# Moving the first expert choice ahead, and placing low-half subtractions between the scatters, in a gated cross-attention and expert layer

## The edit

The first half's logits are now complete before the last attention projection; its first choice is drawn inside the last attention step and its second choice right behind it, before the residuals of the last two groups. Both halves' weights and lower expert numbers are computed on VectorE by one function. The first rank is placed between the gate and the up product of unit 0, and the second rank is spread over the six gate matmuls of unit 5. On GpSimd the scatters of a half are issued in pieces, with the statistics of the last two groups and four low halves (chunks 11, 13, 15, 17) between them; the three low halves that followed the scatters go to VectorE. One chunk less is cut wholly on VectorE in the attention, and ScalarE cuts its high half instead. The last group's attention product is placed inside unit 1, and the router and transposes of the last groups one unit later.

```diff
-BY_DVE = range(IN_A, IN_A + 5)
-LAST = range(CHUNKS - 3, CHUNKS)
+BY_DVE = range(IN_A, IN_A + 4)
+MID = tuple(BY_DVE.stop + 2 * i for i in range(4))
...
             rstd_second(NG - 2)
-            weigh_first()
-            weight_fields(0)
+            scatter(0, 2, 4)
             rstd_second(NG - 1)
-            scatter(0)
+            scatter(0, 4, 10)
+            cut_lo(pool, MID[0])
+            scatter(0, 10, 2 * HT)
+            cut_lo(pool, MID[1])
             weight_fields(1)
-            scatter(1)
-            for i in LAST:
-                cut_lo(pool, i)
+            scatter(1, 0, 6)
+            cut_lo(pool, MID[2])
+            scatter(1, 6, 12)
+            cut_lo(pool, MID[3])
+            scatter(1, 12, 2 * HT)
...
+                if t == NG - 1:
+                    after(v, "const_c", 7)
+                    read_logits(0)
+                    first_choice(0)
...
-            after(v, "const_c", 7)
-            read_logits(0)
+            second_choice(0)
+            weigh(0)
+            softmax_in(NG - 1)
+            slots(0, bank[7])
             residual(NG - 2)
             stats_second(NG - 2)
-            softmax_in(NG - 1)
             turn_h(NG - 3)
-            first_choice(0)
-            second_choice(0)
             softmax_out(NG - 1)
+            product(0)
...
+                    if n == 0 and c == 2:
+                        after(pe, "const_c", 2)
+                        rank_first(bank[7])
+                    if n == 1 and c == 2:
+                        after(pe, "eT", NG)
+                        matched(NG - 1)
...
+                if n == 5:
+                    after(pe, "picked", NH)
+                for i, (k, x_, y_) in enumerate(rest):
+                    ins = pe.matmul(gate[:], x_[:, k, fs], y_[:, k, gs], start=i == 0, stop=i == len(rest) - 1,
+                                    skip_group_check=True)
+                    if i == len(rest) - 1:
+                        ins.then_inc(s["gate_ps"], 1)
+                    if n == 5:
+                        if i == 0:
+                            rank_in_tile(1, bank[5])
+                        for j in range(3 * i, min(3 * i + 3, NT)):
+                            ins = rank_past(1, bank[5], j)
```

More of the change, by code:

```diff
@@ L191, in build @@
             xt_ps xt xp_ps xp sc_ps sc_in sc_max sc_exp eT_ps eT mt_ps s_inv coef resid stats2 mean2 pre2 pow2 rstd2 h_ready
-            hT_ps ht_h ht_l lg_ps lg_read rt picked rank_ps placed wts wts_second low_second w_sign w_tanh fields slots t_expm scattered pads tb tiles_known
+            hT_ps ht_h ht_l lg_ps lg_read rt picked rank_ps placed wts low_expert w_sign w_tanh fields slots t_expm scattered pads tb tiles_known
             chunk_h chunk_lp chunk_lv gate_ps up_ps chunk_hv sil prod act_h act_l dn_ps dn_added
@@ L227, in by_pool @@
         def by_pool(i):
-            return i < IN_A or i in LAST
+            return i < IN_A or i in MID
         def chunks_at(slot_):
@@ L354, in _ @@
             pool.memset(pad_rows[:, D + 1:ROW], 0.0).then_inc(s["const_r"], 3)
[L356 to L371, removed]
             def weight_fields(h):
@@ L380, in weight_fields, with scatter @@
                     .then_inc(s["fields"], 1)
[L382 to L388, removed]
+            def scatter(h, n0, n1):
+                if n0 == 0:
+                    after(pool, "h_ready", HT * (h + 1))
+                    after(pool, "fields", 2 * (h + 1))
+                    after(pool, "low_expert", h + 1)
+                    after(pool, "const_r", 6)
+                    after(pool, "slots", h + 1)
+                for n in range(n0, n1):
                     k, i = n % 2, n // 2
@@ L405, in _ @@
                 done += chunks_at(t)
+            weight_fields(0)
+            scatter(0, 0, 2)
             rstd_second(NG - 2)
-            weigh_first()
-            weight_fields(0)
+            scatter(0, 2, 4)
             rstd_second(NG - 1)
-            scatter(0)
+            scatter(0, 4, 10)
+            cut_lo(pool, MID[0])
+            scatter(0, 10, 2 * HT)
+            cut_lo(pool, MID[1])
             weight_fields(1)
-            scatter(1)
-            for i in LAST:
-                cut_lo(pool, i)
+            scatter(1, 0, 6)
[3 more added lines that the diff above has]
+            scatter(1, 12, 2 * HT)
             for t in range(N_TILES):
@@ L496, in weight_tanh @@
                 sl = slice(HT * h, HT * h + HT)
-                after(a, "wts" if h == 0 else "wts_second", 5 if h == 0 else 3)
-                after(a, "fields", 1)
+                after(a, "wts", 3 * (h + 1))
                 a.activation(wsm[:, 3, sl], wsm[:, 2, sl], ACT.Tanh).then_inc(s["w_tanh"], 1)
@@ L520, in _ @@
             turn_h(NG - 3)
+            weight_tanh(0)
             softmax_exp(NG - 1)
@@ L525, in _ @@
             norm_second(NG - 2)
-            turn_h(NG - 2)
-            weight_tanh(0)
             silu(1)
             silu_hi(0)
+            turn_h(NG - 2)
+            silu_hi(1)
             norm_second(NG - 1)
             silu(2)
-            silu_hi(1)
             turn_h(NG - 1)
@@ L540, in _ @@
                 silu(n)
-                for i in range(i, min(i + 2, CHUNKS)):
-                    cut_hi(i)
-                i = min(i + 1, CHUNKS)
+                more = 3 if n == 4 else 2
+                for j in range(i, i + more):
+                    cut_hi(j)
+                i += more
                 silu_hi(n)
@@ L710, in second_choice, with weigh @@
                 TT(pick[:, sl, :], oh[:, 0], oh[:, 1], ALU.add).then_inc(s["picked"], 1)
[L712 to L718, removed]
+            def weigh(h):
+                sl = slice(HT * h, HT * h + HT)
+                after(v, "picked", h + 1)
+                TT(wsm[:, 0, sl], idx[:, 0, sl], idx[:, 1, sl], ALU.is_lt).then_inc(s["wts"], 1)
+                TT(wsm[:, 1, sl], mx[:, 0, sl], mx[:, 1, sl], ALU.subtract).then_inc(s["wts"], 1)
+                TT(hrows[:, sl, D + 1], idx[:, 0, sl], idx[:, 1, sl], ALU.min).then_inc(s["low_expert"], 1)
+                after(v, "wts", 3 * h + 2)
                 STT(out=wsm[:, 2, sl], in0=wsm[:, 0, sl], scalar=-0.5, in1=wsm[:, 1, sl], op0=ALU.add, op1=ALU.mult)\
-                    .then_inc(s["wts_second"], 1)
+                    .then_inc(s["wts"], 1)
             def slots(h, ps):
@@ L732, in cut_later @@
             def cut_later(u):
-                mine = range(BY_DVE.stop, LAST.start)
+                mine = [i for i in range(BY_DVE.stop, CHUNKS) if i not in MID]
                 first = sum(m for w, m in LATER.items() if w < u)
@@ L756, in _ @@
                     stats_first(2 * t + 3)
-                if 0 <= t - 3:
+                if 0 <= t - 3 < len(BY_DVE):
                     cut_both(BY_DVE[t - 3])
+                if t == NG - 1:
+                    after(v, "const_c", 7)
+                    read_logits(0)
+                    first_choice(0)
                 if 0 <= t - 1:
@@ L762, in _ @@
                     turn_h(t - 3)
-            after(v, "const_c", 7)
-            read_logits(0)
+            second_choice(0)
+            weigh(0)
+            softmax_in(NG - 1)
+            slots(0, bank[7])
             residual(NG - 2)
             stats_second(NG - 2)
-            softmax_in(NG - 1)
             turn_h(NG - 3)
-            first_choice(0)
-            second_choice(0)
             softmax_out(NG - 1)
+            product(0)
             residual(NG - 1)
             stats_second(NG - 1)
-            slots(0, bank[7])
-            turn_h(NG - 2)
-            product(0)
             product_lo(0)
             product(1)
+            turn_h(NG - 2)
             product_lo(1)
+            product(2)
             turn_h(NG - 1)
-            product(2)
             product_lo(2)
@@ L792, in _ @@
             cut_later(3)
-            weigh_second()
+            weigh(1)
             product(4)
@@ L1010, in router, with rank_in_tile @@
                 ins.then_inc(s["lg_ps"], 1)
-            def rank(h, ps):
-                after(pe, "picked", h + 1)
-                last = h == NH - 1
+            def rank_in_tile(h, ps):
                 here_ = HT * h
@@ L1018, in rank, with rank_past, rank_first @@
                           start=True, stop=False, skip_group_check=True)
[L1019 to L1024, removed]
+            def rank_past(h, ps, j):
+                t0, t1 = max(0, j + 1 - HT * h), HT + 1 if h == NH - 1 else HT
+                return pe.matmul(ps[:, t0 * E:t1 * E].rearrange("p (t e) -> p t e", e=E), ones[:],
+                                 bc_mid(pick[:, j, :], t1 - t0), start=False, stop=t1 == t0 + 1, skip_group_check=True)
+            def rank_first(ps):
+                after(pe, "picked", 1)
+                rank_in_tile(0, ps)
+                for j in range(HT - 1):
+                    ins = rank_past(0, ps, j)
                 ins.then_inc(s["rank_ps"], 1)
@@ L1041, in gate_up_down @@
```

(25 more changed lines are left out.)

## The program it belongs to

```python
x = x + tanh(g_xattn) * xattn(layernorm(x), ctx, mask, W, b)      # x: 2 x 1024 x 256, ctx: 2 x 77 x 256
x = x + tanh(g_ffn) * ffn(layernorm(x), ...)

def ffn(h):
    logits = h @ w_router                        # 8 experts
    top_logits, top_idx = top_k(logits, 2)
    scores = softmax(top_logits)
    moe = sum over the 2 chosen e: score * (silu(proj) * gate) @ fc2_w[e],  proj, gate = split(h @ fc1_w[e])
    shared = silu(h @ gate_w) * (h @ up_w) @ down_w      # inner size 512
    return moe + shared
```

## The kernel as it stood

| what | before |
|---|---|
| time, median of 3 runs | 259.99 us (259.25 to 261.15) |
| the profiled execution's own time | 261.08 us |
| its span in the trace | 259.4 us |
| TensorE (PE) busy | 229.9 us, 89% |
| VectorE (DVE) busy | 163.8 us, 63% |
| ScalarE (ACT) busy | 127.0 us, 49% |
| GpSimd (POOL) busy | 119.1 us, 46% |
| the 32 scatters, L390 | 32.0 us, 1000 ns each |
| mean granted clock of TensorE | 0.959 |

### Profiler output for the unedited kernel

How to read it: one execution, slowest core, us unless ns; L and a number is a source line. 1 busy time by engine, 2 the same in 40 slices (tenths; PEclk the granted TensorE clock), 3 DMA queues, 4 the chain that set the end, 5 groups by cost and what they waited for, 6 DMA issues and landing times.

```text
span 259.4 us, 5162 instructions
## 1 busy us (share of the span) xinstructions
PE 229.9 (89%) x1373; PEld 197.5 (76%) x1373; DVE 163.8 (63%) x506; ACT 127.0 (49%) x309; POOL 119.1 (46%) x172
## 2 busy tenths in 40 slices
PE   7688999999993599359989999999999999999981
PEld 7577788898882387148878888888888888887871
DVE  1558877687644353429997756565666656574875
ACT  2256777775520360035532656566565656564320
POOL 1968987545877277710240133434343433434400
PEclk9999999999997599858999999999999999999999
DMA  6999900000222124322400243343434332019855
GB/s 178 273 406 406 384 10 3 0 0 3 82 104 103 44 82 144 124 102 68 125 18 21 61 128 101 106 113 94 115 86 122 92 104 83 24 45 299 253 214 226
DMA packets 18115, 32.05 MB, mean 124 GB/s; under 512 B 3030, under 2 KB 9307, under 8 KB 18088
## 3 DMA queue, kind: packets, MB, share of 16 engines
q1 hardware_dynamic: 14160, 22.42, 27.2%
q0 software_dynamic: 3408, 8.46, 8.7%
q10 hardware_dynamic: 520, 0.84, 0.9%
HBM read 19.95 MB, written 12.67 MB: 126 GB/s over the span
## 4 chain that ended last, share of the span: by engine, by line
PE 66%; DVE 13%; issue 9%; ACT 5%; another core or an unknown queue 3%; DMA 2%; POOL 1%; DVEq 0%; ACTq 0%; POOLq 0%
PE bank L931 42%; PE bank L1049 3%; PE bank L1136 3%; PE bank L1056 3%; PE bank L987 3%; PE bank L1156 3%; DVE ew_lo L237 2%; DVE acc L635 2%; DMA acc<-in_x 2%; DVE act_lo L603 2%; ACT s_in L466 2%; DVE st L641 2%; PE bank L1008 1%; PE bank L1006 1%
## 5 line engine op out<-in xcount | busy, mean ns | idle before, releaser
L418 POOL DMA_INDIRECT parts<-y_out,dst x39 | 39.1, 1002 | 70.8 <-DVE dst L858 67.2
L864 DVE TENSOR_TENSOR act<-act,bank 128x256 f32<-128x256 f32 x39 | 16.4, 421 | 34.3 <-issue 25.0
L390 POOL DMA_INDIRECT rows<-hrows,slot x32 | 32.0, 1000 | 10.9 <-issue 10.0
L554 ACT ACTIVATE act<-bank 128x256 f32<-128x256 f32 x39 | 15.0, 385 | 37.0 <-PE bank L931 37.0
L931 PE MATMUL bank<-ew_hi,m_xt_hi 128*128 x78 | 30.9, 396 | 0.0
L931 PE MATMUL bank<-ew_hi,m_xt_lo 128*128 x78 | 30.8, 395 | 0.0
L931 PE MATMUL bank<-ew_lo,m_xt_hi 128*128 x78 | 30.7, 394 | 0.0
L655 DVE TENSOR_TENSOR act<-act,bank 128x512 f32<-128x512 f32 x16 | 10.9, 684 | 25.6 <-remote 14.5
L430 ACT ACTIVATE act_hi<-act 128x512 fp32r<-128x512 f32 x16 | 10.1, 632 | 31.3 <-DVE act L655 18.2
L931 PE MATMUL bank<-ew_hi,act_hi 128*128 x78 | 25.2, 323 | 0.2 <-DVE act_lo L603 0.2
L931 PE MATMUL bank<-ew_hi,act_lo 128*128 x78 | 21.9, 281 | 0.0
(11 more groups left out here) (164 smaller groups left out, 630.1 us busy)
## 6 DMA issues: line engine op xcount, KB each, us to landing
ew_raw<-in_chunks SPq DMA_DIRECT2D x12, 512.0 KB, 10.8
hrows<-rows SPq DMA_DIRECT2D x39, 130.0 KB, 2.1
acc<-in_x SPq DMA_DIRECT2D x8, 256.0 KB, 4.7
low_buf<-parts SPq DMA_DIRECT2D x4, 512.0 KB
high_buf<-parts SPq DMA_DIRECT2D x4, 512.0 KB, 5.5
sw_raw<-in_chunks SPq DMA_DIRECT2D x3, 512.0 KB, 7.7
out<-acc SPq DMA_DIRECT2D x3, 512.0 KB, 2.6
rows<-pad_rows SPq DMA_DIRECT2D x9, 130.0 KB
```

Of the source, the lines that this page charges most:

```text
L390: pool.indirect_dma_start(out=rows, out_offset=bass.IndirectOffsetOnAxis(ap=slot[:, h, k, i:i + 1], axis=0), in_=hrows[:, HT * h + i, :], ...
L418: pool.indirect_dma_start(out=parts, out_offset=bass.IndirectOffsetOnAxis(ap=dst[:, t:t + 1], axis=0), in_=y_out[:, t % SLOTS, :], in_offs ...
L554: a.activation(act[:, p, 0:I], M_H[p][:, 0:I], ACT.Silu).then_inc(s["m_sil"], 1)
L864: TT(act[:, p, 0:I], act[:, p, 0:I], M_H[p][:, I:2 * I], ALU.mult).then_inc(s["m_prod"], 1)
```

## On the chip

Faster: a run takes 6.2% less time than it did.

The time fell from 259.71 us to 244.39 us (medians of 4 runs each), a ratio of 0.938 (95% interval 0.934 to 0.942).

What follows compares the result with a forecast made beforehand. The prediction took TensorE to set the time around the change, with 13.7 us lost in two stalls. Removing about two fifths, 5.5 us, gave 260.0 - 5.5 = 254.5 us, range 246 to 261.5.

Steps and rivals of the forecast that it cites:

- The reading of the stalls: Two TensorE stretches before the change: instructions arrive slowly while scatters run without a pause; 6.8 and 6.9 us lost.
- the size of what the pauses give back: Low halves between GpSimd's scatters: pauses let instructions come in, removing about two fifths of 13.7 us, 5.5 us.
- the slow clock behind each stall: TensorE after each of its two stalls: a slow clock, down to 0.50, named without a price.
- its best case, 246 us: TensorE's two stalls: all 13.7 us of lost time goes, giving 246 us.
- The earlier start: First half's scatters on GpSimd: with the first choice moved ahead, they begin some 5 us earlier.
- The spread of the second rank: Second rank on TensorE: no longer a run of small instructions that stands alone; no size of its own given.
- The cost on VectorE: VectorE: one conversion less, but the choice delays the last groups' residual; TensorE has units 0 to 2 to cover that.
- The other side, 264 us: Scatters keep pace, stalls move, GpSimd's waits for ScalarE delay the second half; one more 4 us stall; slower overall 0.17.

## Looking back

### Why the prediction was wrong in size

**Main cause.** The gain comes from the four low halves (subtractions of 1.3 us on GpSimd) between the scatters. With these put into the kernel before, nothing reordered, and the three low halves behind its scatters given to VectorE, it took 245.85 us against 260.20 us, 14.3 us less. With the four moved behind the last scatter of the kernel after it took 257.63 us, 13.2 us more than the 244.39 us with them. They act by breaking the row of scatters. With fills of an unused tile in their places, and the low halves behind, TensorE was busy 39.5 of the 40 us from 75 to 115 us: both stalls were gone. That kernel took 248.87 us against 258.57 us for the kernel before on the same chip, and gained less because the four low halves then ran beside three of VectorE's and TensorE waited for those. The kernel before had no such loss, as TensorE waited 0.77 us for VectorE there, so it is no second part of the gain.

**The reading of the stalls held.** It said that TensorE's idle time of 6.8 us and 6.9 us in two stretches of 10 us of the kernel before came from instructions arriving slowly while scatters run on. With the low halves moved behind the scatters, TensorE issued 4 matmuls between 105 and 110 us, in the middle of a product and with no wait on another engine. ScalarE's wait of 7.84 us in the kernel before was not for a producer: the activation's input, a product of TensorE, was done at 76.1 us, and it started at 87.17. That it is the arrival of instructions stays a reading: the trace shows engines late, and not on what.

The Trainium skill, page "Runtime: NRT & Kernel Launch", section "Instruction fetch mechanics", says that each engine refills its instruction buffer in blocks of 16 KiB by a DMA queue of its own. The page of the profile agrees on the size for one instruction queue, 13 packets and 0.21 MB, but shows 14 packets and 0.11 MB, some 8 KB each, on the other. The packet records speak against a wait for such a block. In the kernel before, packets of these two queues start at 77.8, 89.0 and 118.7 us and none between, so both stalls, from 79 to 88 and from 102 to 115 us, began and ended without one.

**The step that failed is the size of what the pauses give back.** The forecast took two fifths of these 13.7 us, 5.5 us, with no row behind the two fifths. Between 75 and 120 us TensorE was in fact busy 42.1 us instead of 29.8 us, 12.3 us more, or nine tenths of that sum. In the second half of the scatters the stall was gone; in the first, ScalarE still waited 3.45 us at 86 us, but TensorE had matmuls at hand and was busy throughout from 80 to 85 us.

**A term was left out.** The forecast named the slow clock behind each stall and gave it no price; its best case, 246 us, held the idle time alone. The clock stays low after TensorE is busy again, as two more stretches of the kernel before show (length, busy time of TensorE, its weight loads, VectorE, ScalarE and GpSimd, then TensorE's clock, the DMA share and GB/s):

```profile
90.00:95.00 5.00, 5.00 (x26) 4.31 (x25) 2.20 (x7) 1.99 (x4) 3.47 (x5) 0.85 0.15 53
...
115.00:120.00 5.00, 5.00 (x20) 4.31 (x19) 4.46 (x11) 3.05 (x6) 0.00 (x0) 0.62 0.32 108
```

Before, the granted clock was 0.63, 0.50 and 0.85 in the three stretches of 5 us from 80 us on, after TensorE had stood almost idle, and again 0.86, 0.50 and 0.62 from 105 us on. With levels at 1.2 and 2.4 GHz that is 10 us at the lower one, twice. After, it was 1.00 throughout. TensorE worked some 10 of those 20 us, at half speed, so about 5 us came back; this is an estimate from the windows. 12.3 and 5 us, less 1.8 us that TensorE now loses from 60 to 75 us (13.24 us busy instead of 15.00), give 15.5 us. The experts' first store moved by 16.6 us; the last 1.1 us are not accounted for.

**The earlier start was sized well and matters little.** The scatters were to begin about 5 us earlier and began 6.0 us earlier, at 58.70. With the scatters started only at 67.03, and without the gaps among the first ten, the kernel took 247.97 us, 3.6 us more than the 244.39 us. All that the change reorders is worth about 1.5 us on top of the pauses alone (245.85 us).

**The spread of the second rank did nothing.** The forecast counted it among the reasons. With the rank in one block the kernel took 244.31 us against 244.39 us. The block had been slow before because a stall lay on it: its small matmuls took from 79.0 to 88.1 us in the kernel before, and sixteen of the seventeen took 0.61 us together once the low halves were put between that kernel's scatters.

**The cost on VectorE was underrated, though small.** The forecast let the first units of the shared part cover the delay of the last groups' residuals. They did not cover all of it. The timeline of TensorE after, at the transposes of the last two groups:

```profile
64.11 0.66 PE L987 MATMUL bank<-ident,hrows 128*128 128x128 f32 x4 [1.05 <-ACT hrows L468]
...
69.01 0.66 PE L987 MATMUL bank<-ident,hrows 128*128 128x128 f32 x4 [0.71 <-ACT hrows L468]
```

These two waits are the 1.8 us above. A price was also missing for the low halves themselves: beside one, a VectorE instruction of 0.17 us took 1.96 us, and beside another a VectorE subtraction took 2.07 us instead of 0.69, for which TensorE waited 1.75 us. The Trainium skill, page "SBUF — State Buffer", section "Who interferes with whom", says that VectorE and GpSimd share a pair of ports, and that the later of two conflicting instructions waits until the first is done. The trace agrees that one waits for the other: with fills in place of the low halves between the scatters, three subtractions of VectorE took 7.35 us beside GpSimd's four, and 2.14 us alone. As to which one waits, the recorded starts differ from it: the VectorE subtraction of 2.07 us starts at 105.68, 0.23 us ahead of GpSimd's, and is the one that waits.

**The other side, 264 us, did not come.** In that case the stalls merely move and GpSimd waits for ScalarE among the scatters. The scatters did keep their pace of 1.28 us, but the gaps between them were enough, and none of the four low halves waited for ScalarE.

### What to carry to other kernels

Where several engines show waits that no producer ends, at the same time, look for what runs through that stretch on another engine. Here it was a row of sixteen indirect DMAs, and other work of 1.3 us after every six to ten of them was worth more than all reordering of the waiting work. Price an idle stretch of TensorE with the half clock behind it. Give the share of it that is expected back a row that supports it, or a range as wide as the whole stretch.

### What the runs showed of the hardware

Sixteen scatters of 128 rows issued every 1.28 us slowed the instructions of TensorE, VectorE, ScalarE and SyncE together: in the kernel before, ScalarE waited 7.84 us with the next activation's input ready, and with the scatters started at 67.03 VectorE began a product some 3.6 us late. The steps are near 0.7 us: SyncE's single register instructions took 690 to 726 ns, and TensorE's matmuls, with the low halves moved behind the scatters, started 0.74 and 2.12 us apart, about one and three such steps. The DMA engines were far from full meanwhile, 0.27 to 0.52 busy in stretches of 5 us in which the kernel before issued scatters throughout. The stall did not come at once: with the scatters started at 67.03, VectorE's product was due at about 75.6, seven scatters into the row, and came at 79.22, while TensorE went on undisturbed until 80. What fills up in that time, and why a pause of 1.5 us mostly clears it, no run here shows; of the instruction queues no packet starts within a stall of the kernel before.
